# A feed-forward stage's unit slices summed on TensorE in 64-column tiles

## The diff under test

Each of the eight slices is now summed by TensorE: its 128 partitions are multiplied by a 128 x 64 matrix that picks the two halves of each value and carries w2 (wsum). Even slices are summed into partitions 0 to 63 of bank 6 and odd ones into 64 to 127, so a call of `sum_units` issues two matmuls of 512 columns with 64 output partitions each. VectorE then adds b2 to the bank and writes acc (`add_b2`), and TensorE multiplies acc by Wout into bank 5 (`outB`), which the next group's transposed rows (`xT` of B) now wait for until `residual_ffn` has read it. The lists of TensorE and ScalarE keep their order apart from the numbering of slices; in VectorE's list the four `sum_pair` go, and `add_b2` takes the place of the last of them.

```diff
-    KP = 4
-    KV = HALF - KP
...
-        wsum = sb("wsum", [P, KP, P])
+        pick = sb("pick", [P, M])
+        wsum = sb("wsum", [P, HALF, M])
...
                 act.wait_ge(B["s_mm"], g + 1)
-                if k < KP:
-                    before(act, B["sum"], g, KP, k + 1 - KP)
-                else:
-                    before(act, B["acc"], g, KV, k - KP + 1 - KV)
+                before(act, B["sum"], g, HALF // 2, k // 2 + 1 - HALF // 2)
                 act.activation(u[:, k, :], bank[5][:, :], ACT.Relu, bias=b1_s[:, k:k + 1],
-                               scale=w1_in[:, k:k + 1]).then_inc(B["uP"] if k < KP else B["uV"], 1)
+                               scale=w1_in[:, k:k + 1]).then_inc(B["u"], 1)
...
             with act.Fori(K + 1, NG) as i:
-                units(i - 2, KP + 0)
                 units(i - 2, 0)
-                units(i - 2, KP + 1)
                 units(i - 2, 1)
+                units(i - 2, 2)
+                units(i - 2, 3)
...
-            def sum_pair(g, k):
-                if is_first(g) and k == 0:
+            def add_b2(g):
+                if is_first(g):
                     dve.wait_ge(s_b1, 1)
 
-                dve.wait_ge(B["uV"], KV * g + k + 1)
-                w = w2_in[:, KP + k:KP + k + 1]
-                if k == 0:
-                    before(dve, B["out_mm"], g)
-                    dve.tensor_scalar(acc[:, :], u[:, KP, :], w, b2_half[:, 0:1], ALU.mult, ALU.add).then_inc(B["acc"], 1)
-                else:
-                    dve.wait_ge(B["acc"], KV * g + k)
-                    dve.scalar_tensor_tensor(acc[:, :], u[:, KP + k, :], w, acc[:, :], ALU.mult, ALU.add).then_inc(B["acc"], 1)
+                dve.wait_ge(B["sum"], HALF // 2 * (g + 1))
+                before(dve, B["out_mm"], g)
+                dve.tensor_scalar(acc[:, :], bank[6][:, :], b2_half[:, 0:1], None, ALU.add).then_inc(B["acc"], 1)
...
-                dve.tensor_tensor(xg(g), bank[6][:, :], xb[:, :], ALU.add).then_inc(B["x"], 1)
+                dve.tensor_tensor(xg(g), bank[5][:, :], xb[:, :], ALU.add).then_inc(B["x"], 1)
...
-            def folded_output():
-
-                dve.wait_ge(ld_out, 48)
-                for k in range(KP):
-                    dve.tensor_scalar(wsum[:, k, :], wout[:, :], w2_in[:, k:k + 1], None, ALU.mult).then_inc(s_wsum, 1)
+            def unit_weights():
+
+                dve.wait_ge(s_ident, 1)
+                dve.wait_ge(ld_inner, 96)
+                dve.tensor_tensor(pick[:, :], ident[:, 0:M], ident[:, M:2 * M], ALU.add).then_inc(s_pick, 1)
+                dve.wait_ge(s_pick, 1)
+                for k in range(HALF):
+                    dve.tensor_scalar(wsum[:, k, :], pick[:, :], w2_in[:, k:k + 1], None, ALU.mult).then_inc(s_wsum, 1)
...
                 norm(C, nC, i - 3)
-                sum_pair(i - 2, 0)
                 norm(A, nA, i)
-                sum_pair(i - 2, 1)
                 residual(A, i - 1)
                 stats(B, nB, i - 1)
                 row_max(C, scoresC, mxC, i - 3)
                 key_term(i)
-                sum_pair(i - 2, 2)
                 row_max(A, simA, mxA, i)
                 aggregate(B, nB, i - 1)
-                sum_pair(i - 2, 3)
+                add_b2(i - 2)
                 tile_max(i)
                 tile_max_diagonal(i)
...
-                    before(pe, B["uP"], g, KP)
-                    before(pe, B["uV"], g, KV)
+                    before(pe, B["x"], g)
...
             def sum_units(g, k):
 
-
-                pe.wait_ge(B["uP"], KP * g + k + 1)
+                pe.wait_ge(B["u"], HALF * g + 2 * k + 2)
                 if k == 0:
-                    before(pe, B["x"], g)
+                    before(pe, B["acc"], g)
                     if is_first(g):
                         pe.wait_ge(s_ob_cp, 1)
-                        pe.wait_ge(s_wsum, KP)
-                        pe.wait_ge(ld_out, 48)
+                        pe.wait_ge(s_wsum, HALF)
+                for side in range(2):
+                    last = pe.matmul(bank[6][side * M:(side + 1) * M, :], wsum[:, 2 * k + side, :], u[:, 2 * k + side, :],
+                                     start=(k == 0), stop=(k == HALF // 2 - 1))
+                last.then_inc(B["sum"], 1)
+
+            def outB(g):
+                if is_first(g):
+                    pe.wait_ge(ld_out, 48)
+                pe.wait_ge(B["acc"], g + 1)
                 for j in range(GT):
-                    last = pe.matmul(bank[6][:, j * P:(j + 1) * P], u[:, k, j * P:(j + 1) * P], wsum[:, k, :],
-                                     start=(k == 0 and j == 0), stop=False, skip_group_check=True)
-                last.then_inc(B["sum"], 1)
-
-            def outB(g):
-                pe.wait_ge(B["acc"], KV * (g + 1))
-                for j in range(GT):
-                    last = pe.matmul(bank[6][:, j * P:(j + 1) * P], acc[:, j * P:(j + 1) * P], wout[:, :],
-                                     start=False, stop=True, skip_group_check=True)
+                    last = pe.matmul(bank[5][:, j * P:(j + 1) * P], acc[:, j * P:(j + 1) * P], wout[:, :],
+                                     start=True, stop=True)
                 last.then_inc(B["out_mm"], 1)
```

More of the change, by code:

```diff
@@ L161, in xattn_ffn_stack @@
         stored = sem("stored")
-        (s_zero, s_ones, s_id0, s_ident, s_rows0, s_rowsT, s_cols, s_w2rep, s_b1, s_b1s, s_wsum, s_wk_mm, s_wk,
+        (s_zero, s_ones, s_id0, s_ident, s_rows0, s_rowsT, s_cols, s_w2rep, s_b1, s_b1s, s_pick, s_wsum, s_wk_mm, s_wk,
          s_cT_mm, s_cT, s_simkey, s_cw2_mm, s_rkey_mm, s_rkey, s_cw2, s_proj_mm, s_proj, s_val_mm, s_val,
@@ L167, in xattn_ffn_stack @@
             sem(n) for n in ("s_zero", "s_ones", "s_id0", "s_ident", "s_rows0", "s_rowsT", "s_cols", "s_w2rep",
-                             "s_b1", "s_b1s", "s_wsum", "s_wk_mm", "s_wk", "s_cT_mm", "s_cT", "s_simkey",
+                             "s_b1", "s_b1s", "s_pick", "s_wsum", "s_wk_mm", "s_wk", "s_cT_mm", "s_cT", "s_simkey",
                              "s_cw2_mm", "s_rkey_mm", "s_rkey", "s_cw2", "s_proj_mm", "s_proj", "s_val_mm", "s_val",
@@ L178, in xattn_ffn_stack @@
                        "w14 hq_mm prod out_mm x")
-        B = stage_sems("B", NORM + "shift s_mm uP uV sum acc xb out_mm x")
+        B = stage_sems("B", NORM + "shift s_mm u sum acc xb out_mm x")
         C = stage_sems("C", NORM + "s_mm mx p rs a aT_mm aT out_mm x")
@@ L525, in _ @@
             evac_xT(B, bank[5], xTB, 0)
-            units(0, KP + 0)
             units(0, 0)
-            units(0, KP + 1)
             units(0, 1)
-            units(0, KP + 2)
+            units(0, 2)
+            units(0, 3)
+            units(0, 4)
             evac_xT(A, bank[0], xTA, 2)
-            units(0, 2)
-            units(0, KP + 3)
-            units(0, 3)
+            units(0, 5)
+            units(0, 6)
+            units(0, 7)
             exps(A, simA, mxA, pA, smA, 2)
@@ L539, in _ @@
             evac_xT(B, bank[5], xTB, 1)
-            units(1, KP + 0)
             units(1, 0)
-            units(1, KP + 1)
             units(1, 1)
-            units(1, KP + 2)
+            units(1, 2)
+            units(1, 3)
+            units(1, 4)
             evac_xT(A, bank[0], xTA, 3)
             evac_xT(C, bank[1], xTC, 0)
-            units(1, 2)
-            units(1, KP + 3)
-            units(1, 3)
+            units(1, 5)
+            units(1, 6)
+            units(1, 7)
             exps(C, scoresC, mxC, pC, smC, 0)
@@ L557, in _ @@
             with act.Fori(K + 1, NG) as i:
-                units(i - 2, KP + 0)
                 units(i - 2, 0)
-                units(i - 2, KP + 1)
                 units(i - 2, 1)
+                units(i - 2, 2)
+                units(i - 2, 3)
                 evac_xT(C, bank[1], xTC, i - 3)
                 evac_xT(A, bank[0], xTA, i)
[L564 to L567, removed]
+                units(i - 2, 4)
+                units(i - 2, 5)
+                units(i - 2, 6)
+                units(i - 2, 7)
                 exps(C, scoresC, mxC, pC, smC, i - 3)
@@ L574, in _ @@
                 evac_xT(B, bank[5], xTB, i - 1)
-            units(6, KP + 0)
             units(6, 0)
-            units(6, KP + 1)
             units(6, 1)
-            units(6, KP + 2)
+            units(6, 2)
+            units(6, 3)
+            units(6, 4)
             evac_xT(C, bank[1], xTC, 5)
-            units(6, 2)
+            units(6, 5)
             high_half(0)
-            units(6, KP + 3)
-            units(6, 3)
+            units(6, 6)
+            units(6, 7)
             exps(C, scoresC, mxC, pC, smC, 5)
@@ L594, in _ @@
             high_half(1)
-            units(7, KP + 0)
             units(7, 0)
-            units(7, KP + 1)
             units(7, 1)
-            units(7, KP + 2)
+            units(7, 2)
+            units(7, 3)
+            units(7, 4)
             gelu(1, 0)
             hidden_norm(0, 1)
-            units(7, 2)
+            units(7, 5)
```

(26 more changed lines are left out.)

## The program it belongs to

```python
def _L0_ffn_ref(x, Win, bin_, W1, b1, W2, b2, Wout, bout):   # M = 64, INNER = 16
    s = jnp.einsum('btd,dm->btm', x, Win) + bin_
    h = jax.nn.relu(s[..., None] * W1 + b1)                  # 16 units for each of 64 values
    g = jnp.einsum('btmh,mh->btm', h, W2) + b2
    return jnp.einsum('btm,md->btd', g, Wout) + bout

x = x + _L0_xattn_ref(_layernorm(x), ctx, ...)               # A
x = x + _L0_ffn_ref(_layernorm(x), Win, ...)                 # B
x = x + _L1_xattn_ref(_layernorm(x), ctx, ctx, ...)          # C
x = x + _L1_ffn_ref(_layernorm(x), W_fc, ...)                # D, E
```

## The kernel as it stood

| what | value |
|---|---|
| time, median of 2 runs | 236.86 us (236.80 to 236.92) |
| profiled execution, its span | 235.6 us |
| TensorE matmul busy | 211.2 us, 90% of the span |
| TensorE weight load busy | 181.0 us, 77% |
| VectorE busy | 183.2 us, 78% |
| ScalarE busy | 167.9 us, 71% |
| GpSimd busy | 91.4 us, 39% |
| mean granted TensorE clock | 0.986 |

### Profiler output for the unedited kernel

How to read it: one execution, slowest core, us unless ns; L and a number is a source line. 1 busy time by engine, 2 the same in 40 slices (tenths; PEclk the granted TensorE clock), 3 DMA queues, 4 the chain that set the end, 5 groups by cost and what they waited for, 6 DMA issues and landing times. The chain is left out here.

```text
span 235.6 us, 5553 instructions
## 1 busy us (share of the span) xinstructions
PE 211.2 (90%) x1550; PEld 181.0 (77%) x1550; DVE 183.2 (78%) x660; ACT 167.9 (71%) x396; POOL 91.4 (39%) x134
## 2 busy tenths in 40 slices
PE   0896989999999999999999998899869989889983
PEld 0775867979969969979889896589558758658883
DVE  0677766979788688698787799999877998988631
ACT  2254185958879779779769689998997775866661
POOL 6633051234360460552533344462344263344330
PEclk9998897999999999999999999999999999999999
DMA  6462210000000000000000000000010110110111
GB/s 185 108 200 72 66 56 13 3 0 13 3 13 0 6 11 0 0 11 0 0 11 0 0 0 3 0 4 0 0 46 3 46 45 0 45 45 0 47 45 45
DMA packets 8302, 6.72 MB, mean 28 GB/s; under 512 B 1234, under 2 KB 8029, under 8 KB 8285
## 3 DMA queue, kind: packets, MB, share of 16 engines
q1 hardware_dynamic: 7840, 5.59, 7.9%
q0 software_dynamic: 416, 0.92, 1.3%
q10 hardware_dynamic: 28, 0.01, 0.0%
HBM read 4.41 MB, written 2.10 MB: 28 GB/s over the span
## 5 line engine op out<-in xcount | busy, mean ns | idle before, releaser
L465 ACT ACTIVATE u<-bank,b_s,w_in 128x512 f32<-128x512 f32 x64 | 44.9, 784 | 12.2 <-PE bank L1204 12.2
L1357 PE MATMUL bank<-wpjT_ln,gnT 128*128 128x128 f32 x256 | 33.3, 278 | 0.6 <-DVE X L876 0.4
L1357 PEld LDWEIGHTS bank<-wpjT_ln,gnT 128*128 128x128 f32 x256 | 31.0, 192 | 1.6 <-issue 1.1
L1218 PE MATMUL bank<-wsum,u 128*128 128x128 f32 x256 | 31.9, 276 | 0.0
L1218 PEld LDWEIGHTS bank<-wsum,u 128*128 128x128 f32 x256 | 30.3, 192 | 0.4
L504 ACT ACTIVATE gnT<-bank 128x512 f32<-128x512 f32 x32 | 19.3, 603 | 8.7 <-PE bank L1346 8.5
L283 POOL TENSOR_TENSOR veB<-mvB,eps 128x4 f32<-128x4 f32 x8 | 3.3, 406 | 49.0 <-DVE mvB L677 49.0
L1346 PE MATMUL bank<-ident,gn 128*128 128x128 f32 x128 | 20.0, 279 | 1.3 <-ACT gnT L504 0.8
L852 DVE BATCH_NORM_STATS2 statsE<-gel 128x6 f32<-128x512 f32 x32 | 20.5, 676 | 0.8 <-ACT gel L493 0.8
L1346 PEld LDWEIGHTS bank<-ident,gn 128*128 128x128 f32 x128 | 14.3, 141 | 6.0 <-issue 2.5
L771 DVE SCALAR_TENSOR_TENSOR acc<-u,w_in,acc 128x512 f32<-128x512 f32 x24 | 18.8, 783 | 0.0
(11 more groups left out here) (166 smaller groups left out, 544.6 us busy)
## 6 DMA issues: line engine op xcount, KB each, us to landing
X<-in_x SPq DMA_DIRECT2D x8, 256.0 KB, 2.9
out<-X SPq DMA_DIRECT2D x8, 256.0 KB, 2.1
CTX<-in_ctx SPq DMA_DIRECT2D x1, 512.0 KB, 4.5
ctxA<-in_ctx SPq DMA_DIRECT2D x8, 64.0 KB, 1.9
wqv<-in_L_xattn_W_qv SPq DMA_DIRECT2D x1, 256.0 KB, 5.1
wfc<-in_L_ffn_W_fc POOLq DMA_DIRECT2D x1, 256.0 KB, 3.9
wpj<-in_L_ffn_W_proj POOLq DMA_DIRECT2D x1, 256.0 KB, 4.2
wk<-in_L_xattn_WK POOLq DMA_DIRECT2D x1, 64.0 KB, 5.0
```

What stands on the lines that cost most here:

```text
L465: act.activation(u[:, k, :], bank[5][:, :], ACT.Relu, bias=b1_s[:, k:k + 1], scale=w1_in[:, k:k + 1]).then_inc(B["uP"] if k < KP else B["u ...
L1218: last = pe.matmul(bank[6][:, j * P:(j + 1) * P], u[:, k, j * P:(j + 1) * P], wsum[:, k, :], start=(k == 0 and j == 0), stop=False, skip_g ...
L1357: last = pe.matmul(bank[7][:, k * P:(k + 1) * P], gnT[:, k, c * P:(c + 1) * P], wpjT_ln[:, c, :], start=(c == 0), stop=(c == HC - 1))
```

## Measured

Slower: a run takes 7.2% more time than it did.

The kernel takes 253.74 us (median of two runs, 251.90 and 255.57) against 236.86 us: 1.0716 times the time before (95% interval 1.0532 to 1.0901), so it is slower by 16.9 us. The profiled execution, the slower of the two runs, spans 253.8 us at a mean granted clock of 0.964.

The account below looks back on a forecast made before the run. The prediction took TensorE to bound the loop. Six groups of added wait and tiles make 11 us, relief of VectorE behind the loop returns 1 to 2 us, giving about 246.5 us, range 239 to 268.

Parts of the forecast that it names:

- TensorE bounds the loop, so the wait adds in full: In the loop: TensorE is busy 16.13 of 16.62 us per iteration, so relieving VectorE buys nothing and a wait is added.
- 1.6 us of empty TensorE per group and 0.2 us for the tiles, six groups, 11 us: Ahead of the spread: maxima wait for last pair, 0.15 us handoff and 0.69 us addition; with tiles 1.8 us per group.
- Pairs overlap and save nothing, four pairs 4.1 us against 3.9: TensorE's sums: an overlapping pair of 64-column tiles costs about one 512-column float32 matmul, 1.02 us, so nothing is saved.
- VectorE's relief behind the loop returns 1 to 2 us: Stretch behind the loop: VectorE is the busier, 16.50 of 16.80 us, so products taken from it may return 1 to 2 us.
- The risk of 268 us without overlap: Summing matmuls: if a pair's tiles do not overlap, each group pays up to 4 us more; one chance in four.

## Afterwards

### Why the prediction was partly right

The prediction was 246.5 us, slower by 9.6 us; the change cost 16.9 us. The main cause is the one it named: VectorE's addition of b2 must wait for the last pair of sums, and since it stands ahead of A's maxima in VectorE's list, TensorE runs dry in every group. Put into the kernel before as one added wait, without any other part of the change, it gave 251.17 us against 237.25 us of the kernel before on the same chip, 13.9 of the 16.9 us with the lower clock that it brings.

- *TensorE bounds the loop, so the wait adds in full.* Right. TensorE's spread moved from 10.57 to 12.14 us behind the inner matmul, and an iteration from 16.62 to 18.2 us. TensorE's wait for the maxima's diagonal rose from 1.2 to 9.1 us in all.
- *1.6 us of empty TensorE per group and 0.2 us for the tiles, six groups, 11 us.* Nearly right, and somewhat too much: 9.3 us. With the gap filled by extra matmuls whose result is not used, so that the clock stayed at its full level, the six groups took 106.3 us against 97.0 before, 1.55 us per group. The tiles' 0.2 us were right: with the maxima ahead of the addition the spread waited for nothing and started 10.77 us behind the inner matmul, against 10.57 before. TensorE's idle time was 1.29 us and not 1.6. The prediction took 0.79 us from the start of the maxima's reduction to the spread, but in the kernel before TensorE was still summing until then; after the change the step took 0.58 us, and the handoff to VectorE 0.05 us instead of the 0.15 us that no row had shown.
- *Pairs overlap and save nothing, four pairs 4.1 us against 3.9.* Right: eight slices took 3.87 us, where four slices took 3.96 us before. Sixteen matmul records of at least 0.592 us each, 9.5 us if they stood end to end, fit into that. The Trainium skill, TensorEngine Tiling (Array Packing), Key Properties, states that different tiles can load weights and multiply in parallel; the trace agrees with its 3.87 us. The risk of 268 us without overlap did not come about (six groups at its 4 us would have made about 270 us).
- *VectorE's relief behind the loop returns 1 to 2 us.* Here the prediction failed. The stretch between the inner matmuls of groups 6 and 7 grew from 14.26 to 15.90 us. The output matmuls now write bank 5, so group 7's transposes waited 1.4 us until VectorE had read that bank and added it to x; this wait was known from the change but had no term in the sum. VectorE's busy time in the stretch fell only from 14.05 to 13.40 us. With the added wait in the kernel before, where the output stays in bank 6, the stretch took 14.25 us; with the changed kernel's output put back into bank 6, together with the two changes of order, it took 14.5 us though VectorE was busy for only 12.1 us of it, so VectorE's relief was worth nothing there even without the wait. How much of the total hangs on the bank was not settled. Behind that stretch, group 7's output matmuls waited another 0.9 us for the addition.
- *The clock was not in the sum at all.* This is the term that was missing. In the profile before, the clock fell only ahead of 40 us; after, it also fell twice inside the loop, where eight matmul records that took 1.14 us in another iteration took 2.05 us, and once behind it, at 194 to 198 us. Runs of the changed kernel at a mean clock of 0.964 took 3.5 us more than those at 0.980. The gap makes the falls frequent: the added wait alone brought the kernel before to 0.959 to 0.963, where its own runs had 0.976 to 0.993, and five extra matmuls in the gap brought the changed kernel to 0.986 to 0.993 and 251.58 us. It is not the only cause. With the gap closed by order, at 0.986 and 246.09 us, the profile still held one fall in the loop, and so did the one with the output matmuls moved as well, where TensorE had waited no longer than 0.2 us in that iteration. What else lets the clock fall was not tested.

The profiled execution after spans 18.2 us more than the one before, and the traces divide it: 0.7 us ahead of the first group, where the runs differ anyway (its inner matmul came between 37.4 and 40.1 us), 9.3 us of waits and tiles in six groups, 4.1 us more in the same groups at the lower clock (110.4 against 106.3 us), 1.6 us in the stretch to group 7 and 2.5 us behind it, of which 0.9 us is the wait for the addition; the third fall of the clock lies in the rest. This is the slower of the two runs, 255.57 us; the other, at a clock of 0.980, took 3.7 us less.

The clock can be seen directly. In the changed kernel's windows, the first line covers the wait and the work behind it, the second the stretch that follows; TensorE was idle 1.3 us in the first, at full level (1.00, which is 2.4 GHz), and stands at the lower level (0.50, 1.2 GHz) in the second:

```profile
122.30:126.00 3.70, 2.41 (x21) 2.39 (x21) 2.48 (x9) 0.88 (x3) 1.23 (x2) 1.00 0.00 0
126.40:129.00 2.60, 2.60 (x13) 2.60 (x14) 1.32 (x10) 1.36 (x4) 1.43 (x3) 0.50 0.02 6
```

The Trainium skill, TensorE: Matmul & The Clock Gate, What's actually happening, states that activity is what releases the throttle and gives the same two levels; the trace agrees, in that stretches without a change of level show only 1.00 and 0.50, and that filling the gap kept the loop at 1.00.

The narrow tiles themselves were nearly free, at 0.2 us per group. With the order of VectorE's list changed and TensorE's output matmuls moved behind other work, the same sums in the same tiles took 244.98 us, and an iteration 17.23 us. Of the 0.6 us by which this iteration is longer than before, the tiles are 0.2 us; the other 0.4 us lie behind the spread, where TensorE waits for GpSimd and for the addition: what was off the path is now a step between two TensorE operations, and it was not hidden altogether. The 3.2% that are left of the total also hold the 1.6 us of the stretch to group 7, 0.9 us behind it, and one fall of the clock.

### What to carry to other kernels

Work taken from a busy helper engine is worth nothing while another engine bounds the loop; what it costs is decided by the dependence that takes its place. A result that goes from TensorE to VectorE and back needs other TensorE work between its two ends, and the engine in the middle should do what others wait for first: here moving two short VectorE operations ahead of the addition gave back 7.6 us, a part of it as a higher clock. A gap on a TensorE that is otherwise full can be charged twice, as these of 1.3 us were: once as idle time and once as a lower clock behind it. And a bank that a change takes over brings a wait of its own; price it too.

### What the runs showed of the hardware

- Two 64-column float32 tiles side by side took 0.93 us for a pair of 512-column matmuls (2.79 us for three pairs, 1.08 us for one alone), although each of the four records of a pair was at least 0.592 us long.
- A run of narrow tiles began about 0.1 us later than full-array sums at the same place: 1.03 us behind the start of A's scores against 0.94 us, and 0.20 us behind the start of the transposition of A's maxima against 0.11 us.
- In the changed kernel TensorE was idle for 1.3 us in each iteration of 18.2 us, and two of the six stretches from 38.8 to 149.1 us held a fall of the clock, at 0.84 and 0.91 on average. With the idle time filled by matmuls none did; with waits of 0.55 us at most in its place one of six did. The changed kernel spread over 3.7 us in its first two runs, but the kernel before also spread over 3.3 us in seven (236.65 to 239.93 us, clocks of 0.993 to 0.976).
- The falls in the loop of the four kernels without the extra matmuls (the changed one, the one with the added wait alone, and the two with the order changed on bank 5), seven in their profiles, all began at the same place, in the one-column matmuls of the softmax sums that follow the spread, or at the attention matmuls right behind them, some 2 to 4 us after the spread's start.
